# Attention scores and values summed over features by accumulated transposes on TensorE

**Profile.** The page is one execution under the profiler, slowest core; times in us unless marked ns, Lnnn a source line. Parts: engine busy times, 40 slices in busy tenths (PEclk is TensorE's granted clock), DMA queues, the critical chain, the costliest instruction groups (busy, mean ns, idle before and its releaser), DMA issues.

```text
span 360.9 us, 5365 instructions
## 1 busy us (share of the span) xinstructions
PE 277.0 (77%) x1341; PEld 183.8 (51%) x1342; DVE 261.5 (72%) x447; ACT 173.0 (48%) x472; POOL 208.4 (58%) x144
## 2 busy tenths in 40 slices
PE   3473338769779889789888789796509999999980
PEld 3241213334444545344544345353508999999970
DVE  0324599999999899998999999941413767767760
ACT  2525125147255265265293352323215888888850
POOL 3015319739549869869779599963220455455451
PEclk9996596999998999989999989897556999999996
DMA  4790000010000110110100100111152344434410
GB/s 101 257 297 7 0 29 0 2 30 0 0 29 2 45 44 1 60 28 0 59 0 2 59 1 15 44 60 44 66 149 64 93 96 106 100 100 104 101 34 1
DMA packets 24605, 20.10 MB, mean 56 GB/s; under 512 B 4966, under 2 KB 20874, under 8 KB 24592
## 3 DMA queue, kind: packets, MB, share of 16 engines
q1 hardware_dynamic: 19936, 12.72, 13.9%
q0 software_dynamic: 2784, 6.33, 5.1%
q10 hardware_dynamic: 1872, 0.90, 0.9%
HBM read 12.43 MB, written 7.97 MB: 57 GB/s over the span
## 4 chain that ended last, share of the span: by engine, by line
PE 38%; DVE 34%; ACT 10%; issue 8%; POOL 5%; DMA 2%; SPq 1%; ACTq 0%; DVEq 0%; POOLq 0%
PE bank L637 10%; PE bank L644 10%; DVE U L903 8%; PE bank L534 6%; DVE av L882 4%; DVE ypad L893 3%; DVE stT L871 3%; DVE inp L897 3%; PE bank L499 2%; POOL qk L429 2%; DVE mx L918 2%; ACT kxT L687 2%; DVE mx L924 2%; PE bank L590 2%; ACT ymix L727 2%
## 5 line engine op out<-in xcount | busy, mean ns | idle before, releaser
L534 PE MATMUL bank<-av,ident 128*128 128x512 f32 x208 | 100.7, 622 | 0.0
L484 POOL DMA_INDIRECT out_dram<-x2s,oid x39 | 38.3, 983 | 50.5 <-DVE x2s L1016 50.5
L534 PEld LDWEIGHTS bank<-av,ident 128*128 128x128 f32 x208 | 41.4, 203 | 49.6 <-issue 48.9
L429 POOL TENSOR_TENSOR qk<-kext 128x3584 f32<-128x3584 f32 x8 | 62.3, 7793 | 6.0 <-ACT kext L758 5.9
L882 DVE TENSOR_TENSOR av<-ps_e,kext 128x2048 f32<-128x2048 f32 x24 | 54.4, 2266 | 0.8
L476 POOL DMA_INDIRECT expert_rows<-rows,pos x32 | 32.1, 1003 | 22.0 <-DVE pos L971 13.8
L637 PE MATMUL bank<-zt,w1t 128*128 128x128 f32 x312 | 43.2, 284 | 0.7 <-ACT zt L784 0.7
L644 PE MATMUL bank<-w2s,qk 128*128 x312 | 42.8, 280 | 0.8 <-ACT qk L790 0.8
L455 POOL TENSOR_TENSOR av<-e,kext 128x2048 f32<-128x2048 f32 x8 | 30.0, 3750 | 21.3 <-ACT e L742 21.3
L1005 DVE TENSOR_TENSOR qk<-bank,b1t 128x512 f32<-128x512 f32 x39 | 27.0, 691 | 20.0 <-PE bank L637 20.0
L637 PEld LDWEIGHTS bank<-zt,w1t 128*128 128x128 f32 x312 | 39.6, 199 | 1.4 <-ACT zt L784 1.4
(11 more groups left out here) (149 smaller groups left out, 490.4 us busy)
## 6 DMA issues: line engine op xcount, KB each, us to landing
rest<-expert_rows SPq DMA_DIRECT2D x39, 65.0 KB, 1.9
zin<-expert_rows SPq DMA_DIRECT2D x39, 64.0 KB
w1s<-in_L_ffn_w_dram SPq DMA_DIRECT2D x1, 2048.0 KB, 9.3
x_in<-in_x_dram SPq DMA_DIRECT2D x7, 256.0 KB, 3.0
expert_rows<-tail SPq DMA_DIRECT2D x5, 129.0 KB, 3.5
out_dram<-x2s,oid POOLq DMA_INDIRECT x39
expert_rows<-tail ACTq DMA_DIRECT2D x4, 129.0 KB, 4.0
b2s<-in_L_ffn_b_dram SPq DMA_DIRECT2D x1, 512.0 KB, 5.0
```

What stands on the lines that cost most here:

```text
L429: return gp.tensor_tensor(dst, q, qo, ALU.mult)
L484: gp.indirect_dma_start(out_rows, bass.IndirectOffsetOnAxis(ap=oid[u][:, 0:1], axis=0), orow[u], None, bounds_check=T - 1, oob_is_err=Fals ...
L534: last = mm(ps_av[:, :], ident[:, :], av[c][:, o, :], start=c == 0 and o == 0, stop=c == NCH - 2 and o == KQ - 1)
```

**Old kernel.**

| | us |
|---|---|
| median of 3 runs | 362.98 (361.15 to 364.98) |
| profiled execution | 362.68 |
| its span in the profile | 360.9 |
| PE busy | 277.0 |
| DVE busy | 261.5 |
| POOL busy | 208.4 |
| ACT busy | 173.0 |

**Computes.**

```python
# modulated_linear: x scaled per batch by style, product with w, scaled by demod, plus bias
x = x + attn(cond(x))        # modulated linear, clip, shift-mix, W_in, relu,
                             # state = state*decay + h over tokens, W_out
kx = modulated_linear(x, ...).reshape(B, N, 16, 8)
scores = einsum('bnhd,bnjd->bnhj', kx, kx) / sqrt(8)
out = einsum('bnhj,bnjd->bnhd', softmax(scores), kx).reshape(B, N, 128)
z = modulated_linear(out, ...)
# ffn: top-1 of 8 experts by softmax(z @ gate_w); gelu(z @ w1[e] + b1[e]) @ w2[e] + b2[e]
x = x + expert_w * y
```

**Patch.** Scores: the products of keys are laid feature by feature ([offset, head] is contiguous for each feature); POOL makes offsets 1 to 7 and 8, ACT the squares for offset 0. TensorE sums the 8 features by 8 transposes that accumulate in one PSUM region for each batch. ScalarE copies the sum, and TensorE turns it back (offsets 0 to 7) and multiplies it by a constant 0/1 matrix `mirror` (offsets 9 to 15). DVE adds offset 8, takes the maximum and subtracts, in PSUM. The exponentials are divided by their sum before the value products, and 16 accumulated transposes per batch sum those, which leaves the result with features on partitions. Three of four value products a group stay on DVE, one on POOL. The host function lays inputs out transposed, so the transposes of matrices and of `x` in the kernel go; five matrices, vectors, gate and biases come in one load. The pipeline has three stages rather than four, and its steps are unrolled. The intermediate `yaff`, `ymix` and `hT` are written to PSUM in place, and four 128-column scans become one of 512. The expert tiles are the same but for the ready-laid `b1`.

```diff
 # TensorE
-                for o in offsets:
-                    last = mm(ps_av[:, :], ident[:, :], av[c][:, o, :], start=c == 0 and o == 0, stop=c == NCH - 2 and o == KQ - 1)
+            def turn(dst, src, start=True, stop=True):
+                return mm(dst, src, ident[:, :], is_transpose=True, start=start, stop=stop)
+            def score_sums(g, half):
...
+                for k in (2 * half, 2 * half + 1):
+                    for d in range(D):
+                        last = turn(ps_s[:, k * P:(k + 1) * P], qk[:, k, d, :, :].rearrange("p o h -> p (o h)"),
+                                    start=d == 0, stop=d == D - 1)
+            def score_tokens(g, half):
...
+                    turn(ps_e[:, k, 0:HALF, :].rearrange("p o h -> p (o h)"), st)
+                    last = mm(ps_e[:, k, HALF + 1:H, :].rearrange("p o h -> p (o h)"), st, mirror[:, :], start=True, stop=True)
+            def value_sums(g, k, first=False):
...
+                for o in range(H):
+                    last = turn(ps_av[:, k * P:(k + 1) * P], av[k][:, o, :, :].rearrange("p d h -> p (d h)"),
+                                start=o == 0, stop=o == H - 1)
+            for s in range(NG + 2):
+                a, b, c = s, s - 1, s - 2
+                residual(a); out_product(c); tokens_x2(a); keys(a); gate_and_tokens(c); tokens_keys(a)
+                value_sums(b, 0, True); head_product(a + 1); value_sums(b, 1); value_sums(b, 3)
+                score_sums(a, 0); score_tokens(a, 0); value_sums(b, 2); head_hidden(a + 1); ranks(c)
+                score_sums(a, 1); score_tokens(a, 1)
 # ScalarE, order of a step
+                exps(b); residual_out(a); z_out(c); x2_rows(a); keys_out(a); keys_extended(a); z_rows(c)
+                head_demod(a + 1); head_mix(a + 1); gate_exp(c); score_out(a, 0); head_style(a + 2)
+                head_relu(a + 1); att_out(b); score_out(a, 1)
 # VectorE
-                    v.reduce_sum(U[:, NLO:NO, :, WRAP:UW], qk[:, NLO:NO, :, :].rearrange("p o k (h d) -> p (o k) h d", d=D), AX).then_inc(s_u_sb, 1)
+            def opposite_sums(g, half):
...
+                v.reduce_sum(ps_e[:, ks, HALF, :].rearrange("p k (r h) -> p k r h", r=2), both, AX).then_inc(s_o8_ps, 1)
+            def maxima(g, half):
...
+                v.reduce_max(mx[:, ks, :], slots_last(ps_e[:, ks, :, :]), AX).then_inc(s_mx_sb, 1)
+            def differences(g, half):
...
+                    last = tt(ps_e[:, k, :, :], ps_e[:, k, :, :], mx[:, k, :].unsqueeze(1).to_broadcast([P, H, H]), ALU.subtract)
+            def value_products(g, k):
...
+                tt(av[k][:, :, :, :], w, vo, ALU.mult).then_inc(s_av_sb[k], 1)
 # GpSimd, order of a step
+                last_value_products(b); score_products(a, 0); opposite_products(a); score_products(a, 1); scatter(c)
```

More of the change, by code:

```diff
@@ L73, in adaln_attn_ffn @@
         ones = sb("ones", [P, P])
+        mirror = sb("mirror", [P, MIR])
         iota_e = sb("iota_e", [P, G, NE])
@@ L146, in adaln_attn_ffn @@
         mine = sb("mine", [P, G, NE])
-        pos = [sb(f"pos{p}", [P, G], U32) for p in range(2)]
+        pos = sb("pos", [P, B], U32)
         base = sb("base", [P, NE])
@@ L208, in adaln_attn_ffn @@
         s_kext_sb = sem("kext_sb")
+        s_diag_sb = sem("diag_sb")
         s_qk_sb = sem("qk_sb")
[L210 to L225, removed]
+        s_qk8_sb = sem("qk8_sb")
+        s_dsum_ps = sem("dsum_ps")
+        s_dsum_sb = sem("dsum_sb")
+        s_o8_ps = sem("o8_ps")
+        s_score_ps = sem("score_ps")
+        s_mx_sb = sem("mx_sb")
+        s_sub_ps = sem("sub_ps")
+        s_e01 = sem("e01")
+        s_e2 = sem("e2")
+        s_e3 = sem("e3_sb")
         s_esum_sb = sem("esum_sb")
         s_rinv_sb = sem("rinv_sb")
[L228 to L231, removed]
+        s_en3_sb = sem("en3_sb")
+        s_en_ps = sem("en_ps")
+        s_av_sb = [sem(f"av_sb{k}") for k in range(G)]
+        s_av_ps = [sem(f"av_ps{k}") for k in range(G)]
         s_attT_sb = sem("attT_sb")
@@ L334, in free_rows @@
[L334 to L342, removed]
-            with sp.Fori(2, (NG - 2) // 2) as i:
-                for p in range(2):
-                    load_x(i * 2 + (2 + p), i, p)
-                    free_rows(i - 2, p)
-            with sp.Fori((NG - 2) // 2 - 2, (NG - 2) // 2) as i:
-                for p in range(2):
-                    free_rows(i, p)
+            for g in range(2, NG):
+                sp.wait_ge(s_o_ps, g - 1)
+                sp.dma_start(x_in[g % 2][:, :], xT[g]).then_inc(x_ld[g % 2], 16)
@@ L360, in _ @@
             sp.wait_ge(s_tails_done, 16 * NE)
-            for p in range(2):
-                sp.wait_ge(scat[p], 16 * G * (NG // 2))
+            sp.wait_ge(s_scat, 16 * B)
             def first_row(q, u):
@@ new lines, in scatter @@
+            def scatter(g):
+                gp.wait_ge(s_x2_rows, g + 1)
+                gp.wait_ge(s_z_rows, g + 1)
+                gp.wait_ge(s_pos_sb, g + 1)
+                gp.nop(nofuse=True)
+                for k in range(G):
+                    i = g * G + k
+                    gp.indirect_dma_start(rows_dram[:, :], bass.IndirectOffsetOnAxis(ap=pos[:, i:i + 1], axis=0),
+                                          rows[:, i, :], None).then_inc(s_scat, 16)
+            for s in range(NG + 2):
+                a, b, c = s, s - 1, s - 2
+                if 0 <= b < NG:
+                    last_value_products(b)
+                if a < NG:
+                    gp.wait_ge(s_kext_sb, a + 1)
+                    score_products(a, 0)
+                    opposite_products(a)
+                    score_products(a, 1)
+                if 0 <= c:
+                    scatter(c)
@@ new lines, in tokens_x2, with keys, tokens_keys @@
+            def tokens_x2(g):
+                pe.wait_ge(s_x2_sb, g + 1)
+                turn4(ps_a, x2T).then_inc(s_x2t_ps, 1)
+            def keys(g):
+                pe.wait_ge(s_x2s_sb, g + 1)
+                pe.wait_ge(s_x2_sb, g + 1)
+                mm(ps_b[:, :], matsT[:, 3, :], x2s[:, :], start=True, stop=True).then_inc(s_kx_ps, 1)
+            def tokens_keys(g):
+                pe.wait_ge(s_kxT_sb, g + 1)
+                pe.wait_ge(s_x2_rows, g + 1)
+                turn4(ps_a, kxT).then_inc(s_kt_ps, 1)
@@ new lines, in value_sums, with out_product @@
+            def value_sums(g, k, first=False):
+                pe.wait_ge(s_av_sb[k], g + 1)
+                if first and g:
+                    pe.wait_ge(s_attT_sb, g)
+                for o in range(H):
+                    last = turn(ps_av[:, k * P:(k + 1) * P], av[k][:, o, :, :].rearrange("p d h -> p (d h)"),
+                                start=o == 0, stop=o == H - 1)
+                last.then_inc(s_av_ps[k], 1)
+            def out_product(g):
+                pe.wait_ge(s_attT_sb, g + 1)
+                if g:
+                    pe.wait_ge(s_z_rows, g)
+                mm(ps_d[:, :], matsT[:, 4, :], attT[:, :], start=True, stop=True).then_inc(s_z_ps, 1)
@@ new lines, in gate_and_tokens, with ranks @@
+            def gate_and_tokens(g):
+                pe.wait_ge(s_zT_sb, g + 1)
+                if g:
+                    pe.wait_ge(s_mine_sb, g)
+                for k in range(G):
+                    last = mm(logits[:, k, :], zT[:, k * P:(k + 1) * P], gatew[:, :], start=True, stop=True)
+                last.then_inc(s_lg_ps, 1)
+                turn4(ps_d, zT).then_inc(s_zt_ps, 1)
+            def ranks(g):
+                pe.wait_ge(s_oh_sb, g + 1)
+                pe.wait_ge(s_base_sb, g + 1)
+                oh = onehot[:, :, :].rearrange("p k e -> p (k e)")
+                mm(ps_l[:, 64:64 + (G + 1) * NE], lower[:, :], oh, start=True, stop=False)
+                for k in range(1, G + 1):
+                    last = mm(ps_l[:, 64 + k * NE:64 + (G + 1) * NE], ones[:, :], oh[:, 0:(G + 1 - k) * NE], start=False, stop=k == G)
+                last.then_inc(s_rank_ps, 1)
@@ L616, in _ @@
-            run_steps(pe, step)
+            pe.wait_ge(s_mir_ld, 16)
+            for s in range(NG + 2):
+                a, b, c = s, s - 1, s - 2
+                if a < NG:
+                    residual(a)
+                if c >= 0:
+                    out_product(c)
+                if a < NG:
+                    tokens_x2(a)
+                    keys(a)
+                if c >= 0:
+                    gate_and_tokens(c)
+                if a < NG:
+                    tokens_keys(a)
+                if 0 <= b < NG:
+                    value_sums(b, 0, True)
+                if a + 1 < NG:
+                    head_product(a + 1)
+                if 0 <= b < NG:
+                    value_sums(b, 1)
+                    value_sums(b, 3)
+                if a < NG:
+                    score_sums(a, 0)
+                    score_tokens(a, 0)
+                if 0 <= b < NG:
+                    value_sums(b, 2)
+                if a + 1 < NG:
+                    head_hidden(a + 1)
+                if c >= 0:
```

(206 more changed lines are left out.)

651 lines of the change are left out of this document (201 added, 450 removed).

**After the run.** The edit cost 1.1% of the run time.

The changed kernel takes 365.74 us (median of 4, 364.76 to 369.28). The kernel before, run beside it, took 363.64 us. The medians are 0.6% apart; the ratio on record is 1.0109, with a 95% interval of 1.006 to 1.0158, a small loss. All ratios here leave out executions more than 1.5% above the fastest of the same kernel. The forecast was 368 us, in the range 345 to 386 us.

The account below looks back on a forecast made before the run. No engine was to fill the 26 us period; a ring of dependent steps with TensorE idle about 6 us would set 28 us a group. From 363 us, +14 for seven periods and -9 for setup and drain gave 368, range 345 to 386.

Parts of the forecast that it names:

- the ring: Group stage: each group runs through dependent steps, 22.5 us of TensorE work plus 6 idle, taken as 28 us; +14 over 7 periods.
- the drain: After the last group: the pipeline empties with one step less, 6 us saved.
- The wait at the maxima: In each group: TensorE stands idle 3 us at the maxima, part of about 6 us idle.
- The waits at the key scalings: In each group: TensorE stands idle 2 us at the key scalings, part of about 6 us idle.
- The waits at the two score copies: In each group: TensorE stands idle 1 to 2 us at the score copies, part of about 6 us idle.
- The opposite case: Group stage: dependent steps and TensorE overlap better, period 24.5 us, 343 us in all; chance of faster 0.35.
- The price of an accumulated transpose: TensorE in each group: about 0.12 us per added transpose, so 96 cost about 11.5 us.
- the work of one group: Per group: TensorE near 22 to 23 us, VectorE about 18, GpSimd about 17, ScalarE about 17; none fills 26 us.
- The setup: Before the first group: without transposes it gives back about 3 us.

**Why the prediction was right.**

**What was said.** The forecast was 368 us, a little slower, because nothing would fill a period any more, while each group would run round a ring of dependent steps: keys, products on GpSimd, score sums, maxima, exponentials, residual, next keys. TensorE would be in the ring with 22.5 us of work and 6 us of idle time. The ring and its members were right. The direction came out right by luck: at full clock the same ring would have made the kernel about 3% faster, and what made it slower, the lower clock behind the waits, is not in the sum. The number was near because two more errors nearly cancelled, in the ring and in the drain.

**The main cause.** The change takes work off VectorE (24.72 to 16.59 us of a 26 us stretch), which had been the bound, but hardly any off TensorE: 768 transposes take 99.9 us where the identity products took 100.7 us, and in a period at full clock TensorE is busy for 21.18 us where it was for 22.07 us. TensorE becomes the longest part of a ring in which it must also wait, 2.66 us a group, until maxima, exponentials and the scaled residual of the finished scores are done. At full clock this ring takes 25.13 us, hardly less than the 25.7 us before. And in only one of the last six periods did it run at full clock throughout. Behind most of these waits the granted clock fell to the lower level (0.57 over 8 us in one group, the key product at 1.92 rather than 1.02 us), and the period rose to 26.25 to 27.94 us. With three products that do nothing put into the wait, the clock stayed up and the kernel took 350.9 rather than 365.7 us, 3.3% faster than the kernel before. That 15 us is what turned a gain into a small loss.

**The ring** was predicted at 28 us (22.5 us of work and 6 us of waits), +14 us over seven periods. It was 26.3 us on average, and the kernel before had 25.5 rather than 26, so +5.4 us. At full clock it was 21.2 us of work and 3.9 us of waits, 25.1 us: 3 us too long in the sum, of which the lower clock gave back a part that nobody had forecast. The wait at the maxima was sized well (3 us predicted, 2.66 measured). The waits at the key scalings were too large: TensorE went on with the gate and the transposes of the other groups, and lost next to nothing there (0.34 us at full clock). The waits at the two score copies were 0.47 us each. So 3.6 to 3.9 us of idle time a group, not 6. That the ring is a ring was shown by leaving out the maxima and differences: TensorE did the same products, VectorE 2.9 us less a group, the wait fell by 1.3 us and the period at full clock by as much (25.1 to 23.8 us), and the kernel took 338.7 us. The opposite case, a period of 24.5 us and 343 us in all, wrote 2 x 7 us for a gain of 1.5 us a period; its 343 us goes with 1.5 x 7 = 10.5 us.

**The price of an accumulated transpose** was put at 0.12 us, from four in a row. A row of 32 at full clock takes 3.66 us, of which 0.27 us is the time of one: (3.66 - 0.27) / 31 = 0.109 us. Of the work of one group, TensorE's was put at 22 to 23 us and took 21.2 at full clock; VectorE's was right (18 against 17.9 us), GpSimd's and ScalarE's were put high (17 against 15.9, 17 against 14.6), which changed nothing. Leaving out 32 of these transposes a group took the kernel to 341.5 us, so they are on the ring.

**The clock** is the term that the sum lacked. The kernel before also ran at 0.96 over 60 to 216 us, but there VectorE set the pace and the slower stretches were hidden: two of its periods, from scan to scan, at a granted clock of 0.93 and of 1.00, are equally long.

```profile
core 0: us, PE busy (x) PEld busy (x) DVE busy (x) ACT busy (x) POOL busy (x), PEclk, DMA share, GB/s
98.01:123.77 25.76, 22.65 (x80) 12.25 (x81) 24.25 (x35) 12.62 (x33) 18.83 (x7) 0.93 0.05 16
123.77:149.46 25.69, 22.07 (x86) 11.94 (x85) 24.43 (x34) 12.73 (x33) 20.97 (x11) 1.00 0.10 31
```

Here TensorE is on the ring, and each slow stretch shows in the period: 12.6 us over six periods. The trace of before could not price this; what could have been said is that a new wait of 3 us on the engine that sets the pace puts its clock at risk.

The page "TensorE: Matmul & The Clock Gate" of the Trainium skill, section "HAM oscillation — how this bites in real kernels", describes this pattern, a wait in each turn of a loop with a slow burst behind it, paid each time. The trace agrees for most groups: 1.92 us rather than 1.02 behind the wait. It also shows that not every such wait does it: the wait of 3.10 us at 73 us brought no lower clock, and with 18 products added at another place the clock stayed at 1.00 with waits of 2.40 us. What decides between the groups is left open.

**The setup** was predicted 3 us shorter and was 3.8 us shorter (first scan at 18.35 rather than 22.12 us). **The drain** was predicted 6 us shorter and was not: from the last scan to the end it took 160.87 rather than 159.96 us. The pipeline has one stage less, yet from the last scan to the first expert product it took 69.8 us in both kernels. A part of the reason is the clock again: in the last group TensorE does 64 transposes in one row at the end of a pause. Busy time and granted clock of the changed kernel in that stretch:

```profile
core 0: us, PE busy (x) PEld busy (x) DVE busy (x) ACT busy (x) POOL busy (x), PEclk, DMA share, GB/s
240.00:241.00 1.00, 0.46 (x2) 0.46 (x3) 1.00 (x3) 0.00 (x0) 1.00 (x1) 0.50 0.00 0
...
244.00:245.00 1.00, 1.00 (x7) 1.00 (x6) 1.00 (x1) 0.00 (x0) 0.00 (x0) 0.50 0.00 0
245.00:246.00 1.00, 1.00 (x9) 1.00 (x8) 0.79 (x4) 0.00 (x0) 0.00 (x0) 0.72 0.00 0
246.00:247.00 1.00, 1.00 (x12) 1.00 (x11) 0.00 (x0) 0.00 (x0) 0.00 (x0) 1.00 0.00 0
```

It starts at the lower level, about 7 transposes in a microsecond and 12 in the first microsecond at full clock. The row took 9.64 us, where 64 at 0.109 us take 7.1: 2.5 us of the 6.9 us that the drain was off. What took the rest was not traced; with products in the waits the stretch behind the last scan was 3.5 us shorter. So the ring was 8.6 us too long in the sum and the drain 6.9 us too short, and the two errors nearly cancelled.

**What to carry to other kernels.**

Taking work off the busiest engine pays only down to the next bound, and that may be a chain through several engines rather than an engine: add up the chain that one group must run through before the next may pass the same point, with the ordered work of each engine in it. Where TensorE is in that chain, look at the granted clock behind its waits: a wait of 2.7 us cost another 2.6 us in some groups here, and three idle products in it gave 15 us back. The same three products elsewhere in the group gave nothing (365.7 us in the four shortest executions): at full clock they lengthen the period to 27.49 us, about what the lower clock had made of it.

**What the hardware showed that was not expected.**

- Two periods with the same instructions (151 on TensorE in each) took 25.13 and 27.74 us, and what tells them apart is the granted clock (1.00 and 0.88 on average, 0.57 over 8 us of the second).
- Transposes alone raise the clock. At 241 us TensorE is at 0.50, does nothing but transposes, and is at 1.00 from 246 us on.
- A wait is not enough to lower it: behind a wait of 3.10 us the key product took 1.02 us, behind one of 2.66 us it took 1.92 us, in one execution.
- A fp32 transpose of 128 x 128 that accumulates in PSUM counts as one instruction and comes every 0.109 us in a row of 32 at full clock; a fp32 product counts as two.
